# Rearranging the lead-in of a state-space layer plus gated feed-forward kernel: phase arithmetic, transposes, and the second layer norm

### What does this kernel compute?

```python
# block 1: diagonal state-space layer, 32 complex channels
h  = layernorm(x)
Lam_bar = exp(Lam * Delta)                  # complex, |Lam_bar| < 1
Bu = h @ B_bar                              # 2048 -> 32 complex
xs[t] = Lam_bar * xs[t-1] + Bu[t]           # scan over the sequence
y  = 2 * real(xs @ C) + D * h
x1 = x + layernorm(y)
# block 2: gated feed-forward, 8-bit weights, hidden size 5632
h2 = layernorm(x1)
f  = down(silu(gate(h2)) * up(h2))          # W = (wq - 128) * scale
out = x1 + layernorm(f)
```

### What was edited?

All edits are in the lead-in.

- The phase is reduced to one turn by adding and subtracting 1.5 * 2^23 and a clamp, four operations in place of eight.
- The 16 GpSimd operations that build the diagonal matrix of D become one VectorE operation.
- The coefficient work on GpSimd waits for the second tile in place of the third.
- The transposes of consecutive tiles go to different PSUM banks, so a tile waits for the copies of the tile before the last.
- The normalisation constants of a tile are computed in the middle of the next tile's statistics. ScalarE copies tile 1's transpose out before it applies tile 2, and VectorE applies tile 3.
- For x1, VectorE no longer takes statistics: its mean is that of u less the shift of y, and ScalarE sums squares about that mean, 512 columns at a time, while VectorE adds the residual. Each tile is then applied half by ScalarE and half by VectorE, into two buffers.

```diff
+ROUND = float(1.5 * 2 ** 23)
...
+    def lt_bank(j, h):
+        return psb[(4 + h) if j % 2 == 0 else (7, 3)[h]]
+
+    def xt_bank(k, h):
+        return psb[2 * k + h]
+
+    def lead_xn(k):
+        return xnbuf if k == 0 else t1buf[0]
...
+                    q_.wait_ge(xn_dve, NO[0])
...
-        g.wait_ge(konst, 4)
-        g.wait_ge(dcol_in, 16)
-        for kt in range(16):
-            g.tensor_scalar(ddiag[:, kt * 128:(kt + 1) * 128], id_bf[:, :],
-                            dcol[:, kt:kt + 1], None,
-                            ALU.mult).then_inc(diag_ok, 1)
...
-        g.wait_ge(u_in[0], 16)
+        g.wait_ge(u_in[3], 16)
...
+        def square_x(k, c):
+
+            s_.wait_ge(x_mean, k + 1)
+            if c < 3:
+                s_.wait_ge(y_hd, 3 * k + c + 1)
+            else:
+                s_.wait_ge(x1_ok, k + 1)
+            if 4 * k + c >= 1:
+                s_.wait_ge(x_sq, 4 * k + c)
+            s_.activation(sqout[:, :],
+                          ubuf[spill[k][0]][:, 512 * c:512 * c + 512],
+                          AF.Square, bias=nmx[k],
+                          accum_out=ssq[k][:, c:c + 1]).then_inc(x_sq, 1)
+
+        def lead_root_x(k):
+            s_.wait_ge(x_sq, 4 * (k + 1))
+            s_.activation(ssq[k], ssq[k], AF.Identity,
+                          accum_out=ssum[k]).then_inc(x_sum, 1)
+            s_.wait_ge(x_sum, k + 1)
+            s_.activation(sd_x[k], ssum[k], AF.Sqrt, bias=c_eps,
+                          scale=1.0 / D).then_inc(x_sd, 1)
+
+        def lead_apply_x(k):
+            s_.wait_ge(x_nm, k + 1)
+            s_.activation(lead_xn(k)[:, 0:1024],
+                          ubuf[spill[k][0]][:, 0:1024], AF.Identity,
+                          scale=rs_x[k], bias=nm_x[k]).then_inc(xn_ok, 1)
...
         apply_a(0, 1)
         evac_a(0, 0)
         sqrt_a(2)
+        evac_a(0, 1)
         apply_a(0, 2)
-        evac_a(0, 1)
         sqrt_a(3)
-        apply_a(0, 3)
         evac_a(0, 2)
         evac_a(0, 3)
         root_y(0)
         root_y(1)
-        root_x(0)
-        apply_x(0)
+        for c in range(4):
+            square_x(0, c)
+        lead_root_x(0)
+        square_x(1, 0)
+        square_x(1, 1)
+        lead_apply_x(0)
+        square_x(1, 2)
+        square_x(1, 3)
+        lead_root_x(1)
         evac_x(0, 0)
-        root_x(1)
-        apply_x(1)
+        lead_apply_x(1)
         evac_x(0, 1)
...
+        def lead_transposes_a(j):
+            t.wait_ge(a_app, j + 1)
+            for h in range(2):
+                if j >= 2:
+                    wait_evac(t, j - 2, h)
...
-        transposes(0, 0, t1buf[0], a_app, 1)
-        transposes(0, 1, t1buf[1], a_app, 2)
+        lead_transposes_a(0)
+        lead_transposes_a(1)
         bu_product(0, 0)
-        transposes(0, 2, t1buf[0], a_app, 3)
-        transposes(0, 3, t1buf[1], a_app, 4)
+        lead_transposes_a(2)
+        lead_transposes_a(3)
+        carry(0, 0)
         skip_products(0)
-        carry(0, 0)
         bu_product(0, 1)
         carry(0, 1)
...
-        v.tensor_scalar(ph_q[:, :], ph_p[:, :], 1.0 / TWO_PI, None,
+
+        v.tensor_scalar(ph_q[:, :], ph_p[:, :], 1.0 / TWO_PI, ROUND,
+                        ALU.mult, ALU.add).then_inc(coef, 1)
+        v.wait_ge(coef, 7)
+        v.tensor_scalar(ph_r[:, :], ph_q[:, :], -ROUND, -TWO_PI, ALU.add,
                         ALU.mult).then_inc(coef, 1)
-        v.wait_ge(coef, 7)
-        v.tensor_copy(ph_i, ph_q[:, :]).then_inc(coef, 1)
         v.wait_ge(coef, 8)
-        v.tensor_copy(ph_r[:, :], ph_i).then_inc(coef, 1)
+        v.tensor_tensor(ph_q[:, :], ph_r[:, :], ph_p[:, :],
+                        ALU.add).then_inc(coef, 1)
         v.wait_ge(coef, 9)
-        v.scalar_tensor_tensor(ph_p[:, :], ph_r[:, :], -TWO_PI, ph_p[:, :],
-                               ALU.mult, ALU.add).then_inc(coef, 1)
-        v.wait_ge(coef, 10)
-        v.tensor_scalar(ph_r[:, :], ph_p[:, :], PI, None,
-                        ALU.is_gt).then_inc(coef, 1)
-        v.wait_ge(coef, 11)
-        v.scalar_tensor_tensor(ph_p[:, :], ph_r[:, :], -TWO_PI, ph_p[:, :],
-                               ALU.mult, ALU.add).then_inc(coef, 1)
-        v.wait_ge(coef, 12)
-        v.tensor_scalar(ph_r[:, :], ph_p[:, :], -PI, None,
-                        ALU.is_lt).then_inc(coef, 1)
-        v.wait_ge(coef, 13)
-        v.scalar_tensor_tensor(ph_p[:, :], ph_r[:, :], TWO_PI, ph_p[:, :],
-                               ALU.mult, ALU.add).then_inc(phase_ok, 1)
+        v.tensor_scalar(ph_p[:, :], ph_q[:, :], PI, -PI, ALU.min,
+                        ALU.max).then_inc(phase_ok, 1)
...
+                if c == 1 and q == 0 and j >= 1:
+                    norm_a(0, j - 1)
...
+        def diagonal():
+
+            v.wait_ge(konst, 4)
+            v.wait_ge(dcol_in, 16)
+            v.tensor_tensor(
+                ddiag.rearrange("p (k t) -> p k t", k=16),
+                id_bf.unsqueeze(1).to_broadcast([128, 16, 128]),
+                dcol.unsqueeze(2).to_broadcast([128, 16, 128]),
+                ALU.mult).then_inc(diag_ok, 1)
+
+        def lead_apply_a(j):
+            v.wait_ge(a_nm, j + 1)
+            v.wait_ge(a_app, j)
+            v.wait_ge(tp_mm, 2 * (j - 2) + 2)
+            v.tensor_scalar(t1buf[j % 2][:, :], ubuf[tile_buf(j)][:, :],
+                            rs_a[j % 2], nm_a[j % 2], ALU.mult,
+                            ALU.add).then_inc(a_app, 1)
+
+        def lead_residual(k, c):
+
+            ub = ubuf[spill[k][0]]
+            v.wait_ge(y_rs, k + 1)
+            v.wait_ge(a_app, front_of(k) + 1)
+            uc = ub[:, 512 * c:512 * c + 512]
+            v.scalar_tensor_tensor(
+                uc, y_bank(0, k, c), rs_y[k], uc, ALU.mult,
+                ALU.add).then_inc(y_hd if c < 3 else x1_ok, 1)
+
+        def lead_mean_x(k):
+
+            v.wait_ge(y_sh, k + 1)
+            v.tensor_tensor(nmx[k], shift[:, k:k + 1], mv_a[k][:, 0:1],
+                            ALU.subtract).then_inc(x_mean, 1)
+
+        def lead_norm_x(k):
+            v.wait_ge(x_sd, k + 1)
+            v.reciprocal(rs_x[k], sd_x[k]).then_inc(x_rs, 1)
+            v.wait_ge(x_rs, k + 1)
+            v.tensor_tensor(nm_x[k], nmx[k], rs_x[k],
+                            ALU.mult).then_inc(x_nm, 1)
+
+        def lead_apply_x(k):
+            v.wait_ge(x_nm, k + 1)
+            v.tensor_scalar(lead_xn(k)[:, 1024:2048],
+                            ubuf[spill[k][0]][:, 1024:2048], rs_x[k],
+                            nm_x[k], ALU.mult, ALU.add).then_inc(xn_dve, 1)
...
         stats_a(0, 0)
         stats_a(0, 1)
-        norm_a(0, 0)
+        diagonal()
         stats_a(0, 2)
-        norm_a(0, 1)
         evac_half_a(0)
         stats_a(0, 3)
-        norm_a(0, 2)
         evac_half_a(1)
         norm_a(0, 3)
+        lead_apply_a(3)
+        scan(0, 0)
         evac_half_a(2)
-        scan(0, 0)
         evac_half_a(3)
         carry_copy(0, 0)
         scan(0, 1)
@@ -1301,14 +1410,20 @@
         stats_y(0, 0)
         stats_y(0, 1)
         norm_y(0, 0)
-        residual(0, 0)
+        lead_mean_x(0)
+        for c in range(4):
+            lead_residual(0, c)
         norm_y(0, 1)
-        stats_x(0, 0)
-        residual(0, 1)
-        norm_x(0, 0)
-        stats_x(0, 1)
+        lead_mean_x(1)
+        lead_residual(1, 0)
+        lead_residual(1, 1)
+        lead_norm_x(0)
+        lead_apply_x(0)
+        lead_residual(1, 2)
+        lead_residual(1, 3)
         evac_half_x(0)
-        norm_x(0, 1)
+        lead_norm_x(1)
+        lead_apply_x(1)
         evac_half_x(1)
```

More of the change, by code:

```diff
@@ L9 @@
 U8 = mybir.dt.uint8
-I32 = mybir.dt.int32
 AF = mybir.ActivationFunctionType
@@ L128, in build_program @@
     ph_r = vf32(127, 256)
-    ph_i = arena[:, 128 * KB:129 * KB].bitcast(I32)
     iot = vf32(129, 256)
@@ L177, in build_program @@
     zinit = col(172)
+    ssq = [col(188, 4), col(192, 4)]
+    ssum = [col(196), col(197)]
+    nmx = [col(198), col(199)]
+    sqout = vf32(139.5, 512)
     c_dimn, c_c1l, c_ta, c_tb = col(173), col(174), col(175), col(176)
@@ L200, in y_bank @@
         return ps[s5_base(q) + 3] if qu % 2 == 0 else ps[7 - s5_base(q)]
-    def xt_bank(q, h):
-        return psb[h] if q == 0 else tr_bank(q, h)
+    def lt_bank(j, h):
[4 more added lines that the diff above has]
+        return xnbuf if k == 0 else t1buf[0]
     def s2_bank_ap(p, dg, ti):
@@ L216, in build_program @@
     sd_in, dcol_in, diag_ok = sem("sd_in"), sem("dcol_in"), sem("diag_ok")
-    y_hd = sem("y_hd")
+    y_hd, xn_dve, x_mean, x_sq, x_sum = (
+        sem("y_hd"), sem("xn_dve"), sem("x_mean"), sem("x_sq"),
+        sem("x_sum"))
     u_in = [sem(f"u_in{i}") for i in range(4)]
@@ L427, in mul @@
             g.tensor_tensor(out, a, b, ALU.mult).then_inc(coef_p, 1)
-        g.wait_ge(coef, 16)
+        g.wait_ge(coef, 13)
         g.wait_ge(coef_a, 5)
@@ L610, in emit_scalar @@
         s_.activation(sinraw[:, :], ph_p[:, :], AF.Sin).then_inc(sin_ok, 1)
```

(92 more changed lines are left out.)

### What did one profiled run look like?

One profiled execution on the slowest core, in us unless ns is written; L12 is line 12 of the kernel. 1 busy time (PEld: TensorE's weight loads), 2 busy tenths in 40 slices (PEclk: granted clock), 3 DMA queues, 4 the chain that ended last, 5 costly groups with the idle time before them and its releaser, 6 DMA issues.

```text
span 2037.4 us, 28926 instructions; the slowest of 8 cores (2024.0 to 2037.4 us)
## 1 busy us (share of the span) xinstructions
PE 1945.6 (95%) x11072; PEld 1054.9 (52%) x11072; DVE 700.1 (34%) x1098; ACT 524.2 (26%) x575; POOL 368.0 (18%) x593
## 2 busy tenths in 40 slices
PE   3599999999999999999999999999999999999996
PEld 2488854455444444455444444445444444488852
DVE  5557233443431132353441222252421222131134
ACT  3676300553431000274342000053230000031101
POOL 5134310121312100121221200012111100032200
PEclk9799999999999999999999999999999999999998
DMA  7978986744466533674546643283466544299854
GB/s 203 303 235 299 366 314 218 275 166 148 164 225 221 184 143 112 217 262 173 172 159 234 221 166 147 94 306 131 160 206 212 191 155 149 79 350 393 290 218 164
DMA packets 87252, 429.22 MB, mean 211 GB/s; under 512 B 10192, under 2 KB 10192, under 8 KB 67024
## 3 DMA queue, kind: packets, MB, share of 16 engines
q0 software_dynamic: 74880, 342.39, 48.3%
q1 hardware_dynamic: 12240, 84.99, 12.2%
HBM read 225.76 MB, written 33.55 MB: 127 GB/s over the span
## 4 chain that ended last, share of the span: by engine, by line
PE 87%; DMA 5%; DVE 3%; ACT 2%; issue 2%; DVEq 0%; ACTq 0%; SPq 0%; POOLq 0%
PE ps L959 30%; PE ps L918 27%; PE ps L930 26%; DMA arena<-wg 4%; PE ps L788 2%; PE ps L805 2%; DVE arena L1053 1%; DMA arena<-wu 1%; PE ps L835 1%; PE ps L837 1%; ACT arena L687 0%; DMA arena<-uprev 0%; ACT L758 0%; ACT arena L649 0%; DVE arena L1177 0%
## 5 line engine op out<-in xcount | busy, mean ns | idle before, releaser
L918 PE MATMUL ps<-arena 128*128 128x512 bf16 (+1 forms) x3520 | 648.4, 338 | 10.8 <-DMA arena<-wg 7.8
L930 PE MATMUL ps<-arena 128*128 128x512 bf16 (+1 forms) x3520 | 646.5, 337 | 4.8 <-DMA arena<-wu 3.8
L959 PE MATMUL ps<-arena 128*128 128x512 bf16 x2816 | 608.6, 379 | 0.0
L918 PEld LDWEIGHTS ps<-arena 128*128 128x128 bf16 x3520 | 345.2, 98 | 280.6 <-issue 15.0
L930 PEld LDWEIGHTS ps<-arena 128*128 128x128 bf16 x3520 | 343.0, 98 | 265.9 <-issue 7.4
L959 PEld LDWEIGHTS ps<-arena 128*128 128x128 bf16 x2816 | 275.5, 98 | 331.9
L758 ACT ACTIVATE arena<-ps,arena 128x512 bf16<-128x512 f32 (+1 forms) x220 | 132.1, 601 | 1220.1 <-PE ps L918 1219.3
L1228 DVE SCALAR_TENSOR_TENSOR arena<-ps,arena 128x512 bf16<-128x512 f32 (+1 forms) x220 | 141.5, 643 | 769.1 <-PE ps L930 736.4
L513 POOL DMA_DIRECT2D arena<-wg x220 | 118.2, 537 | 677.6 <-PE ps L918 583.2
L1237 DVE TENSOR_SCALAR arena<-arena 128x5632 bf16<-128x5632 bf16 x76 | 123.8, 1629 | 317.9 <-DMA arena<-wd 317.9
L518 POOL DMA_DIRECT2D arena<-wu x220 | 121.1, 550 | 521.5 <-PE ps L930 516.6
(11 more groups left out here) (114 smaller groups left out, 613.1 us busy)
## 6 DMA issues: line engine op xcount, KB each, us to landing
arena<-wg POOLq DMA_DIRECT2D x220, 512.0 KB, 4.5
arena<-wu POOLq DMA_DIRECT2D x220, 512.0 KB, 4.0
arena<-wd POOLq DMA_DIRECT2D x76, 1408.0 KB, 6.0
arena<-uprev SPq DMA_DIRECT2D x16, 1024.0 KB, 9.0
arena<-u SPq DMA_DIRECT2D x16, 1024.0 KB, 13.3
x1sp<-arena SPq DMA_DIRECT2D x16, 1024.0 KB, 4.9
arena<-x1sp SPq DMA_DIRECT2D x16, 1024.0 KB, 10.7
out<-arena SPq DMA_DIRECT2D x16, 1024.0 KB, 8.0
```

Source lines behind the costliest of these rows:

```text
L918: mm = t.matmul(ffn_bank(p, 2 * hb)[:, 0:n_tok], wgb[b][:, kt * 128:(kt + 1) * 128], xnt[p % 2][:, kt * n_tok:(kt + 1) * n_tok], start=(kt ...
L930: mm = t.matmul(ffn_bank(p, 2 * hb + 1)[:, 0:n_tok], wub[b][:, kt * 128:(kt + 1) * 128], xnt[p % 2][:, kt * n_tok:(kt + 1) * n_tok], start ...
L959: mm = t.matmul(s2_bank_ap(p, dg, ti), Hbuf[:, hb * n_tok + ti * 128: hb * n_tok + (ti + 1) * 128], wdp[r][:, o * 512:(o + 1) * 512], star ...
```

### How fast was the old version?

| | |
|---|---|
| time, median of 3 | 2042.53 us (2040.91 to 2044.07) |
| the profiled execution's own time | 2039.08 us |
| its span on the slowest core | 2037.4 us |
| spans of the eight cores | 2024.0 to 2037.4 us |
| TensorE matmul busy | 1945.6 us, 95% of the span |
| VectorE / ScalarE / GpSimd busy | 34% / 26% / 18% |
| chain that ended last: TensorE | 87% of the span |
| chain: DMA / VectorE / ScalarE / issue | 5% / 3% / 2% / 2% |

### What was expected?

TensorE, 95% busy, was taken to bound pass 0 behind a lead-in chain of VectorE and ScalarE steps. Savings 1.7 + 3 - 1.5 + 5.5, about 8.7 us, less about 1 us given back, led to 2035 us, range 2029.5 to 2040.5.

### Faster or slower?

The kernel needs nearly the same time, 0.3% less.

The changed kernel takes 2035.54 us (2033.51 to 2037.49, 6 runs) against 2042.06 us (median of 6 runs), a ratio of 0.997 (0.9959 to 0.9982). On another chip it took 2034.15 us, 0.9981 (0.9973 to 0.999) of the kernel before.

A forecast was written before the change was run, and what follows sets the result against it.

The forecast's parts named there:

- Eight phase operations become four, 1.7 us: Lead-in: the eight phase operations run from 6.72 to 10.32 us; four like them take half, saving 1.7 us.
- the first B product waits less, 3 us: Lead-in: its 3.15 us wait for a copy behind tile 2's apply shrinks; copy moved ahead, constants sooner, 3 us off.
- the diagonal costs 1.5: Lead-in: the new diagonal costs VectorE about 2 us, partly while it would wait for tile 2; charged at 1.5.
- The x1 part saves 5.5 us: End of lead-in: statistics beside the residual save 5 us, halved applies 2, less 1.5 for last square and two small steps.
- It comes off the end: Whole span: what the lead-in loses should come off the kernel's end almost whole.
- About 1 us is given back to stores and loads of pass 1: Front of pass 1: loads wait for x1 stores and TensorE idles 6.6 us of 24, so about 1 us is lost.
- Behind the lead-in pass 0 is bound by TensorE, so a shift is kept: Pass 0 behind the lead-in: TensorE is busy 58.10 us of 60 in one window, so lead-in savings persist.
- The other side (table loads on ScalarE between squares, roots and applies): Lead-in: ScalarE table loads, with weights and tiles crowded together, eat the gain and push pass 1 tiles late; 2045 us.
- the part forecast at a third: Lead-in work ahead of the x1 part: forecast at 3.2 us, a third of the gain.

### Why was the prediction right, and where its reasons were not?

The forecast was 2035 us (2029.5 to 2040.5), a gain of about 7.7 us; the result was 2035.54, a gain of 6.5, and 4.1 us on another chip. The size is right; the sum behind it is not, so that the number came out is in part luck.

**Main cause of the measured gain.** The lead-in became about 3.2 us shorter (the ninth gate-times-up product of the feed-forward ended at 118.9 us instead of 122.1, mean of the cores), and TensorE waited less for weights in the later passes (7.2 us per core instead of 9.3), because the two cores of a pair (neighbours 0 and 1, 2 and 3, and so on) no longer run side by side. In the two traces the mean core gains about 7.1 us, 3.2 ahead of the ninth product and 3.9 behind it. The second part was not foreseen. Two runs show it by intervention.

- Holding the pair together in the changed kernel, by idle work on VectorE, let the slowest core start the feed-forward no later, and took the time from 0.9981 to 1.001 of the kernel before (2034.15 and 2039.03 us); weight waits rose from 6.4 to 9.8 us per core. This also moved the ninth product by 1.5 us, which is not enough for the 4.9.
- Pushing the pair apart in the kernel before, by one wait that made one core of each pair start the feed-forward at 74.1 to 76.6 us instead of by 70.5, cost nothing that could be measured (ratio 1.0001, 0.9988 to 1.0014); weight waits fell from 9.3 to 5.2 us per core. That a late core simply finds its weights already there does not explain this: on the three cores whose own start moved by less than 0.7 us (0, 5 and 6) the waits fell as well, from 10.6 to 3.9 us.

Over all eight traces, the 17 pairs less than 3 us apart waited 7.3 to 11.9 us per core for weights (mean 9.7), the 15 pairs more than 3 us apart 3.2 to 9.4 (mean 5.5); the changed kernel on the first chip has the two highest of the latter (7.8 and 9.4). The shift of the ninth product and the change in weight waits, added up, give the change of the mean core's span over the compared runs within 1.7 us for five of the six kernels run after the forecast; for the x1 part alone (the second layer norm) they give 3.4 us of gain where the compared runs have none, and its traced execution was the shortest of its runs.

Where the distance comes from: the matrices of C are loaded behind the coefficient work, and one core of each pair gets them about 4 us later than the other. Before, the scan's products were ready at 41.1 to 42.0 us on all cores, and by then C had landed on both. With them ready at 37.0 to 38.7 us one core goes on at once, and the other waits for C to 40.1 to 43.2. Of the 5.0 us by which the two then start the feed-forward apart (mean of the pairs), 4.0 stand already at the start of y.

The Trainium skill, "HBM Reference", section "Specifications (TRN2)", states that the two cores of a domain share its bandwidth. The traces agree so far as the core of a pair that issues later lands later (8.3 against 11.7 us for the same load before). That HBM is what they contend for in the later passes no run here isolates.

**Step by step.** 

- *Eight phase operations become four, 1.7 us; the first B product waits less, 3 us; the diagonal costs 1.5; together 3.2 us.* The scan's products were ready 3.8 us sooner (41.55 to 37.76, mean of the cores), so this sum was 0.6 us short. But y started only 2.1 us sooner (41.75 to 39.65, mean of the cores): half of the cores then waited for C, which the forecast did not have in its chain. It read the chain of one core, on which C had landed only 0.1 us before the scan's products were ready (41.3 and 41.4 us).
- *The x1 part saves 5.5 us.* Mis-sized: from y to the first feed-forward matmul 28.0 us became 25.4 on average, 2.6 us saved; with the x1 part alone it became 24.2, 3.8 us saved. Two prices were left out. A square of 512 columns holds ScalarE 0.91 us with the read of its sum, while VectorE's residual delivers one each 0.68 us. And in the changed kernel six of the eight cores run part of y at a granted clock of 0.50, the 1.2 GHz level, where one core did before: one product each 0.42 us in place of 0.22, and 5.8 to 7.4 us for y of both tiles in place of 4.3 to 4.5. Four of the six had stood idle for C for 1.8 to 5.9 us; two had not, and what took their clock down stays open.
- *It comes off the end.* For the x1 part it did not: alone it made the first feed-forward matmul 3.8 us and the ninth product 2.1 us earlier and the kernel no faster (ratio 1.0008, 0.9998 to 1.0018), and the change without it had the full gain (0.9975, 0.9962 to 0.9989). Part of it is given back as in the next point: the tiles of pass 1 landed only 0.9 to 1.1 us earlier. What takes the rest stays open.
- *About 1 us is given back to stores and loads of pass 1.* The wait is right. From first matmul to ninth product 1.5 us of 4.7 were given back. The loads of pass 1 were issued 4.1 us earlier and landed 2.8 to 3.0 us earlier; before, the last apply released them on every core, after the change the landing of the x1 store on at least seven of the eight (core 0: store landed 65.02, load issued 65.09 us).
- *Behind the lead-in pass 0 is bound by TensorE, so a shift is kept.* This is the step that failed. With C loaded early, the lead-in was the shortest of all (ninth product at 117.5 us) and the kernel only 0.9992 (0.9982 to 1.0001) of before: the passes behind hold 5 to 10 us of waits for weights per core, and their sum goes with how far the cores of a pair are offset.
- *The other side (table loads on ScalarE between squares, roots and applies).* None stood there: the squares, sums, roots and applies from 52.99 to 64.83 us on core 0 have no table load among them.

What the offset does to a single weight load, and on which shared part, was not measured; that a pair further apart waits less is shown, why it does is not.

### What carries over to other kernels?

When several cores run one program against shared memory, a shorter start can be worth less, or more, than its length: compare all cores' traces at a mark behind the edited part, and only then at the end. A load that lands just in time on one core is the next limit on its neighbour, so read the landing on every core before crediting compute that runs ahead of it. When parts of a change are credited by the chain, run each part alone; here the part with the largest forecast was worth nothing, and the part forecast at a third was worth all.

### What did the runs show of the hardware?

An accumulated activation is two instructions with a gap. Timeline of the changed kernel, core 0, ScalarE: the square takes 0.72 us, the read of its sum 0.19, and the next square starts 0.91 us after the one shown first.

```profile
54.19 0.72 ACT L712 ACTIVATE arena<-arena 128x512 f32<-128x512 f32 x1 [0.39 <-ACT arena L712]
...
54.82 0.19 ACT L712 ACTIVATION_READ_ACCUMULATOR arena<-arena 128x1 f32 x1
...
55.10 0.72 ACT L712 ACTIVATE arena<-arena 128x512 f32<-128x512 f32 x1
```

The diagonal, moved from GpSimd to VectorE, held GpSimd up: six small products that took 1.24 us before took 3.02 beside it. The coefficient work started 2.8 us sooner on core 0 and issued C no sooner there (29.40 against 28.93 us); besides these products, its last operation took 1.92 us in place of 0.85, beside VectorE's apply of tile 3. On core 1 that operation took 0.84 us, and C was issued 0.6 us sooner than before.

```profile
16.58 2.28 DVE L1235 TENSOR_TENSOR arena<-arena 128x2048 bf16<-128x2048 bf16 x1
...
16.79 3.02 POOL L440 TENSOR_TENSOR arena<-arena 128x1 f32<-128x1 f32 x6
```

The Trainium skill, "SBUF — State Buffer", section "Who interferes with whom", states that a VectorE instruction with two SBUF inputs contends with a GpSimd instruction that reads SBUF; these two rows agree.

The lower TensorE clock is not tied to the wait in front of it alone. In the changed kernel core 3 had stood idle 5.9 us ahead of y and ran it at a granted clock of 0.50; core 4 had gone on without a wait for C and ran it at 0.50 as well; core 1, which had not waited either, ran it at 1.00.
